# Two of three float16 products of a tile in one matmul of 512 columns, in a graph attention layer

## The edit

The values' low part lies right behind the high part, so the high weights meet both in one matmul of 512 columns, which fills a whole PSUM bank: columns 0 to 255 hold high x high, to which low x high is added, and columns 256 to 511 hold high x low. ScalarE copies the upper half to SBUF and VectorE adds the halves into `z`. To make room, the last feature's column now carries the divisor, and the weights of the other 255 have the last feature's weights subtracted; their sum with that feature's residual gives the mean. The residual's instruction also sums (`accum_out`), GpSimd makes the mean from it, ScalarE squares the centred values and sums them, and GpSimd goes on from there. The reduced weights are made once, at the start. The normalisation of a row tile moves one step later.

```diff
-        v = sb("v", [P, 2, NT, 2, D + 2], F16)
+        v = sb("v", [P, 2, NT, 2, D], F16)
...
-                    out, rows = acc[c % 2][:, 0:DV], slice(c * P, (c + 1) * P)
-                    pe.matmul(out, w_half[:, gpar, t, HIGH, rows], v[:, par, t, HI, 0:DV], start=(t == 0), stop=False)
-                    pe.matmul(out, w_half[:, gpar, t, HIGH, rows], v[:, par, t, LO, 0:DV], start=False, stop=False)
-                    mm = pe.matmul(out, w_half[:, gpar, t, LOW, rows], v[:, par, t, HI, 0:DV], start=False, stop=(t == NT - 1))
+                    rows, vt = slice(c * P, (c + 1) * P), v[:, par, t].rearrange("p k d -> p (k d)")
+                    pe.matmul(acc[c % 2][:], w_half[:, gpar, t, HIGH, rows], vt, start=(t == 0), stop=False)
+                    mm = pe.matmul(acc[c % 2][:, 0:D], w_half[:, gpar, t, LOW, rows], vt[:, 0:D],
+                                   start=False, stop=(t == NT - 1))
...
-                    wait(pe, y_ok, s - 1 + U0)
+                    wait(pe, z_ok, s - 1)
...
+            def upper_half(r):
+
+                act.wait_ge(acc_ps, r + 1 + A0)
+                wait(act, z_ok, r)
+                nc.scalar.activation(upper[:], acc[r % 2][:, D:2 * D], ACT.Copy).then_inc(up_ok, 1)
+
+            def squares(r):
+
+                slot, row, i = row_home(r)
+                act.wait_ge(mean_ok, r + 1)
+                wait(act, sq_ok, r)
+                nc.scalar.activation(sq[:], yb[:, slot, row], ACT.Square, bias=nmu[:, slot, row:row + 1],
+                                     accum_out=ssq[:, slot, row:row + 1]).then_inc(sq_ok, 1)
...
+                    if s > 0:
+                        upper_half(s - 1)
                     if at.xpose:
                         x_high(n + 1)
...
-                    if at.after_first:
-                        normalise(at)
+                    if s > 1:
+                        normalise(s - 2)
+                    if s > 0:
+                        squares(s - 1)
...
+                def halves(self):
+
+                    dve.wait_ge(up_ok, self.k)
+                    nc.vector.tensor_tensor(z[:], acc[self.i][:, 0:D], upper[:], ALU.add).then_inc(z_ok, 1)
...
-                    nc.vector.scalar_tensor_tensor(out=yb[:, self.slot, self.c], in0=acc[i][:, 0:D],
-                                                   scalar=rd[:, i:i + 1], in1=xr[:, self.slot, self.c],
-                                                   op0=ALU.mult, op1=ALU.add).then_inc(y_ok, 1)
-
-                def moments(self):
-                    wait(dve, y_ok, self.k + U0)
-                    self.st = link(nc.vector.bn_stats(st[:, self.i], yb[:, self.slot, self.c]))
-
-                def variance(self):
-                    wait(dve, dve_chain, self.st)
-
-                    nc.vector.memset(spare[:, 3:4], 0.0)
-                    nc.vector.bn_aggr(mv[:, self.slot, self.c], st[:, self.i]).then_inc(bn_ok, 1)
...
+                    nc.vector.scalar_tensor_tensor(out=yb[:, self.slot, self.c, 0:D1], in0=z[:, 0:D1],
+                                                   scalar=rd[:, i:i + 1], in1=xr[:, self.slot, self.c, 0:D1],
+                                                   op0=ALU.mult, op1=ALU.add,
+                                                   accum_out=sums[:, self.slot, self.c:self.c + 1]).then_inc(y_ok, 1)
...
-                                                          scalar=cq[:, c % 2, j:j + 1],
+                                                          scalar=words[:, (first + c) * TQ + j, 1:2],
```

More of the change, by code:

```diff
@@ L76, in gat_kernel @@
     QC = TQ * P
-    DV = D + 1
     NM = NX + D
+    D1 = D - 1
+    PM = NX + D1
     NG = NM + 2
@@ L110, in gat_kernel @@
         xr = sb("xr", [P, 2, R, D])
-        wt_hl = sb("wt_hl", [P, 2, KB, NM], F16)
+        wt_hl = sb("wt_hl", [P, 2, KB, PM], F16)
         xT = sb("xT", [P, 2, 2, KB, P], F16)
@@ L117, in gat_kernel @@
         down = sb("down", [P, 4, 2])
-        cq = sb("cq", [P, 2, TQ])
         rd = sb("rd", [P, 2])
-        st = sb("st", [P, 2, 6])
-        mv = sb("mv", [P, 2, R, 2])
-        ve = sb("ve", [P, 2])
+        sums = sb("sums", [P, 2, R])
+        nmu = sb("nmu", [P, 2, R])
+        ssq = sb("ssq", [P, 2, R])
+        ve = sb("ve", [P, 2, R])
         rs = sb("rs", [P, 2])
-        nm = sb("nm", [P, 2])
         nb = sb("nb", [P, 2])
+        sq = sb("sq", [P, D])
+        upper = sb("upper", [P, D])
+        z = sb("z", [P, D])
+        tot = sb("tot", [P, 2])
         code = sb("code", [P, 2, 2 * P], I32)
@@ L133, in gat_kernel @@
         ones = sb("ones", [P, P])
+        zeros = sb("zeros", [P, R, 1])
         g_st = sb("g_st", [P, 16])
@@ L175, in gat_kernel @@
         y_ok = sem("y_ok")
-        bn_ok = sem("bn_ok")
+        up_ok = sem("up_ok")
+        z_ok = sem("z_ok")
+        last_ok = sem("last_ok")
+        wp_ok = sem("wp_ok")
+        mean_ok = sem("mean_ok")
+        sq_ok = sem("sq_ok")
         rs_ok = sem("rs_ok")
@@ L207, in gat_kernel @@
         hi_chain = sem("hi_chain")
-        U0, A0, B0 = 2, 1, 1
+        U0, A0 = 2, 1
+        wp = yb[:, 1].rearrange("p r d -> p (r d)")[:, 0:KB * PM].rearrange("p (k o) -> p k o", k=KB)
         g_x = xg[:, 0, 0]
@@ L251, in __init__, with row_home @@
                 self.mask = self.s + 7 < STEPS
+        def row_home(r):
+            return r // R % 2, r % R, r % 2
         def x_home(X):
@@ L326, in group @@
                     if c == 1 and G < GROUPS - 1:
-                        wait(sp, bn_ok, G * 4 + B0)
+                        wait(sp, mean_ok, G * 4)
                         if G < 1:
@@ L375, in _ @@
                                     pattern=[[-1, P]], channel_multiplier=1).then_inc(ident_ok, 1)
-            pool.wait_ge(consts_ok, 13)
+            pool.wait_ge(consts_ok, 14)
             K = 3
@@ L394, in group @@
                         four_words(at.G + 4)
-                    i, s = c % 2, at.s
-                    wait(pool, bn_ok, s + 1 + B0)
-                    nc.gpsimd.tensor_tensor(ve[:, i:i + 1], mv[:, gpar, c, 1:2], consts[:, 0:1], ALU.add).then_inc(pool_chain, 1)
+                    slot, row, i = row_home(at.s)
+                    s = at.s
+                    if c == 0:
+                        wait(pool, xr_in[slot], 32 * b + 16 * gp + 16)
+                        wait(pool, stored[slot], 32 * b + 16 * gp + 16)
+                        nc.gpsimd.tensor_tensor(yb[:, slot, :, D1:D], xr[:, slot, :, D1:D], zeros[:], ALU.add).then_inc(last_ok, 1)
@@ new lines, in group @@
+                    wait(pool, y_ok, s + 1 + U0)
+                    nc.gpsimd.tensor_tensor(tot[:, i:i + 1], sums[:, slot, row:row + 1], xr[:, slot, row, D1:D],
+                                            ALU.add).then_inc(pool_chain, 1)
+                    wait(pool, last_ok, at.G + 1)
+                    wait(pool, pool_chain, s * K + 1)
+                    nc.gpsimd.tensor_tensor(nmu[:, slot, row:row + 1], tot[:, i:i + 1], consts[:, 2:3],
+                                            ALU.mult).then_inc(mean_ok, 1)
@@ L399, in group @@
+                    wait(pool, sq_ok, s + 1)
+                    nc.gpsimd.tensor_scalar(ve[:, slot, row:row + 1], ssq[:, slot, row:row + 1], 1.0 / D, LN_EPS,
+                                            ALU.mult, ALU.add).then_inc(pool_chain, 1)
                     wait(pool, o_ok, s - 1)
-                    wait(pool, pool_chain, s * K + 1)
-                    nc.gpsimd.tensor_tensor(rs[:, i:i + 1], ve[:, i:i + 1], consts[:, 1:2], ALU.pow).then_inc(pool_chain, 1)
                     wait(pool, pool_chain, s * K + 2)
-                    nc.gpsimd.tensor_tensor(nm[:, i:i + 1], mv[:, gpar, c, 0:1], rs[:, i:i + 1], ALU.mult).then_inc(pool_chain, 1)
+                    nc.gpsimd.tensor_tensor(rs[:, i:i + 1], ve[:, slot, row:row + 1], consts[:, 1:2], ALU.pow).then_inc(pool_chain, 1)
@@ L404, in group @@
+                    wait(pool, mean_ok, s + 1)
                     wait(pool, pool_chain, s * K + 3)
-                    nc.gpsimd.tensor_tensor(nb[:, i:i + 1], consts[:, 2:3], nm[:, i:i + 1], ALU.subtract).then_inc(rs_ok, 1)
+                    nc.gpsimd.tensor_tensor(nb[:, i:i + 1], nmu[:, slot, row:row + 1], rs[:, i:i + 1],
+                                            ALU.mult).then_inc(rs_ok, 1)
             for X in range(GN):
@@ L441, in project @@
                     for xp, wp in PARTS:
-                        mm = pe.matmul(ps_w[i][:, 0:NM], xT[:, i, xp, kb, :], wt_hl[:, wp, kb, :],
+                        mm = pe.matmul(ps_w[i][:, 0:PM], xT[:, i, xp, kb, :], wt_hl[:, wp, kb, :],
                                        start=(kb == 0 and xp + wp == 0), stop=(kb == KB - 1 and wp == 1))
@@ L550, in _ @@
         def _(act):
-            act.wait_ge(consts_ok, 13)
+            act.wait_ge(consts_ok, 14)
             nc.scalar.activation(spare[:, 0:1], consts[:, 0:1], ACT.Exp)
@@ L577, in values @@
                 act.wait_ge(dj_ok, n + 1)
```

(98 more changed lines are left out.)

## The computation

```python
Wh = einsum('bnd,od->bno', x, W)
s1, s2 = Wh @ a[:D, 0], Wh @ a[D:, 0]
e = leaky_relu(s1[:, :, None] + s2[:, None, :], 0.2)
e = where(adj > 0, e, -9e15)
h = softmax(e, axis=-1) @ Wh
y = x + h
out = (y - mean(y)) / sqrt(var(y) + 1e-5)     # over the 256 features
```

## Where the time went without the edit

| | |
|---|---|
| time, median of 3 runs | 852.57 us |
| the profiled execution's time | 851.57 us |
| its span in the profile | 849.8 us |
| TensorE busy (PE) | 822.0 us, 97% |
| weight loads (PEld) | 722.2 us, 85% |
| VectorE busy (DVE) | 769.8 us, 91% |
| ScalarE busy (ACT) | 538.6 us, 63% |
| GpSimd busy (POOL) | 161.1 us, 19% |
| chain that ended last | PE 92%, of it the three aggregation matmuls 79% |

### Its profile

How to read it: one execution, slowest core, us unless ns; L and a number is a source line. 1 busy time by engine, 2 the same in 40 slices (tenths; PEclk the granted TensorE clock), 3 DMA queues, 4 the chain that set the end, 5 groups by cost and what they waited for, 6 DMA issues and landing times.

```text
span 849.8 us, 19474 instructions
## 1 busy us (share of the span) xinstructions
PE 822.0 (97%) x7314; PEld 722.2 (85%) x7314; DVE 769.8 (91%) x2012; ACT 538.6 (63%) x776; POOL 161.1 (19%) x582
## 2 busy tenths in 40 slices
PE   6589999999999999999999999999999999999996
PEld 4478888888888888888888888888888888888885
DVE  4889999999999999989999999999999999999972
ACT  5677666676676666666766766666667667665411
POOL 0001212112121121121121121211211211112221
PEclk9899999999999999999999999999999999999999
DMA  9699999999899999999999899999999999899300
GB/s 313 204 214 319 274 226 207 251 275 260 206 231 232 240 262 263 228 204 238 240 269 258 247 233 214 226 247 274 258 220 232 211 247 238 242 239 233 120 26 26
DMA packets 139999, 194.28 MB, mean 229 GB/s; under 512 B 20992, under 2 KB 70400, under 8 KB 139904
## 3 DMA queue, kind: packets, MB, share of 16 engines
q1 hardware_dynamic: 106640, 176.18, 81.7%
q10 hardware_dynamic: 33264, 16.84, 7.2%
HBM read 176.16 MB, written 16.84 MB: 227 GB/s over the span
## 4 chain that ended last, share of the span: by engine, by line
PE 92%; DMA 2%; DVE 1%; ACT 0%; issue 0%; SPq 0%; ACTq 0%
PE acc L451 27%; PE acc L452 26%; PE acc L450 26%; PE ps_w L442 9%; PE ps_x L435 3%; DMA xr<-in_x 2%; PE ps_c L460 2%; DVE w L811 0%; ACT mask L594 0%; DVE ps_e L796 0%; DVE mask L774 0%; SPq L293 0%; DVE yb L739 0%; DVE code L782 0%; DVE in_range L890 0%
## 5 line engine op out<-in xcount | busy, mean ns | idle before, releaser
L451 PE MATMUL acc<-v,w 128*128 128x257 f16 x2048 | 562.6, 275 | 0.0
L450 PE MATMUL acc<-v,w 128*128 128x257 f16 x2048 | 558.2, 273 | 0.4 <-DVE w L811 0.4
L452 PE MATMUL acc<-v,w 128*128 128x257 f16 x2048 | 556.1, 272 | 0.0
L811 DVE SCALAR_TENSOR_TENSOR w<-s1r,cq,ps_e 128x512 f32<-128x512 f32 x512 | 346.3, 737 | 0.7 <-issue 0.2
L594 ACT ACTIVATE mask<-adj_q,consts 128x2048 uint8<-128x2048 int32 x126 | 327.1, 2596 | 6.7 <-DMA adj_q<-in_adj 4.1
L450 PEld LDWEIGHTS acc<-v,w 128*128 128x128 f16 x2048 | 198.3, 97 | 30.9 <-DVE w L811 0.7
L452 PEld LDWEIGHTS acc<-v,w 128*128 128x128 f16 x2048 | 201.9, 99 | 26.3
L451 PEld LDWEIGHTS acc<-v,w 128*128 128x128 f16 x2048 | 199.0, 97 | 25.7
L611 ACT ACTIVATE yb<-yb,nb,rs 128x256 f32<-128x256 f32 x128 | 76.9, 601 | 131.2 <-POOL nb L405 131.2
L565 ACT ACTIVATE xT<-ps_x 128x256 f16<-128x256 f32 x128 | 49.1, 384 | 132.8 <-PE ps_x L435 121.3
L398 POOL TENSOR_TENSOR ve<-mv,consts 128x1 f32<-128x1 f32 x128 | 24.6, 192 | 510.8 <-DVE mv L751 510.8
(11 more groups left out here) (63 smaller groups left out, 382.6 us busy)
## 6 DMA issues: line engine op xcount, KB each, us to landing
adj_q<-in_adj SPq DMA_DIRECT2D x128, 1024.0 KB, 11.8
xr<-in_x SPq DMA_DIRECT2D x33, 512.0 KB, 15.4
out_y<-yb ACTq DMA_DIRECT2D x32, 512.0 KB
xg<-in_x SPq DMA_DIRECT2D x31, 512.0 KB, 10.2
s1r<-s_rows SPq DMA_DIRECT2D x31, 256.0 KB, 9.4
s_rows<-words ACTq DMA_DIRECT2D x31, 2.0 KB
w_sb<-in_L_gnn_W SPq DMA_DIRECT2D x1, 256.0 KB, 2.9
a_sb<-in_L_gnn_a SPq DMA_DIRECT2D x1, 2.0 KB, 2.6
```

The source lines that it names most:

```text
L450: pe.matmul(out, w_half[:, gpar, t, HIGH, rows], v[:, par, t, HI, 0:DV], start=(t == 0), stop=False)
L451: pe.matmul(out, w_half[:, gpar, t, HIGH, rows], v[:, par, t, LO, 0:DV], start=False, stop=False)
L452: mm = pe.matmul(out, w_half[:, gpar, t, LOW, rows], v[:, par, t, HI, 0:DV], start=False, stop=(t == NT - 1))
L811: last = nc.vector.scalar_tensor_tensor(out=w[:, slot, c * TQ + j], in0=s1r[:, slot], scalar=cq[:, c % 2, j:j + 1], in1=edge_bytes[:, j * ...
```

## On the chip

Change in run time: -1.6%.

The kernel takes 838.45 us (median of 4 runs, 836.68 to 839.31) where it took 852.58 us beside it: 14.1 us less, a ratio of 0.9839 with a 95% interval of 0.9823 to 0.9855.

What follows compares the result with a forecast made beforehand. TensorE was taken to bound the steady stretch; fewer columns and instructions were to save about 0.08 us per row tile, 10 us in all, with about 2 us lost at beginning and end. Forecast 843 us, between 831 and 853.

Steps and rivals of the forecast that it cites:

- the aggregation matmuls' own spacing: Steady stretch, TensorE busy for all of 200 us: 48 matmuls of 257 columns take 5.32 us per row tile, 110.8 ns each.
- 3.7 ns "for each instruction": Aggregation matmuls: time beyond 107.1 ns of columns falls to each instruction; one fewer per source tile saves 16 x 3.7 ns per row tile.
- the three columns: Aggregation matmuls: 768 columns instead of 771 per source tile save 0.02 us per row tile, 2.6 us over 128 row tiles.
- Some 2 us: Beginning and end of the kernel: the rewritten weights and the longer last chain cost about 2 us.
- VectorE was to become shorter: VectorE loses batch statistics (418 + 177 ns) and a small copy, and gains one add near 420 ns.
- ScalarE to stay below TensorE: ScalarE gains a copy and squares, some 1 us per row tile, reaching 4.2 us in a step of 6.2.
- The way to the slow side: ScalarE's late copy delays VectorE's add, then TensorE's next row: 0.15 us per step, 864 us; slower by over 0.5%: chance 0.12.

## Looking back

### Why the prediction was right, and where its sum was off

**What bounds.** The prediction said that TensorE bounds the steady stretch and that the aggregation matmuls' own spacing decides. It does: TensorE is busy for 200 of 200 us before and after, and in every run the time followed the length of a row tile's matmuls. 843 us was forecast, between 831 and 853; 838.45 was measured, beside 852.58 before. (Its own sum, 852.6 - 10 + 2, gives 844.6.)

**The main cause.** A row tile is 128 output nodes, summed over 16 source tiles; weights and values are split into a high and a low float16 part, and each source tile took three matmuls (high x high, high x low, low x high). The aggregation's matmuls of one row tile went from 5.32 to 5.20 us, 128 x 0.12 = 15.4 us. Two thirds of that do not come from merging two matmuls into one, but from the 256 columns and the new place of the rows, which the merge needed. With three matmuls left as they were, but 256 columns instead of 257 (which leaves out the divisor's column, so that the output is not the reference's) and the rows of the values 576 instead of 516 bytes apart, a row tile took 5.24 us and the kernel 840.97 us beside 851.39: 10.4 us less. The merge itself is the last 0.04 us per row tile, 2.5 ns for one instruction less per source tile, 5.1 us; with the merge alone undone the kernel took 841.57 us, 3.1 us more than the kernel after.

**The step that was off.** The sum split 110.8 ns per matmul into 107.1 ns of columns at the full clock and 3.7 ns "for each instruction", so that one instruction less saved 16 x 3.7 ns per row tile, and the three columns only 0.02 us: 0.08 us and 10 us in all. Both terms were mis-sized, in opposite directions, so that the total came out as near as it did is in part luck. An instruction costs 2.5 ns and not 3.7, 5.1 us in all and not 7.6. The columns, with the place of the rows, which the sum had put at nothing, gave 10.2 us and not 2.6. At rows of 576 bytes, a matmul of 257 columns takes 110.0 ns and one of 256 takes 109.2: 0.8 ns, twice the column's 0.42. At rows of 516 bytes, the matmul of the high weights and the low values takes 113.4 ns; moving the rows alone to 576 bytes brought it to 110.0 ns and the kernel from 851.45 to 846.79 us. An average over three matmuls hid this: in the trace of the kernel before, the three differed by 4 ns with equal shapes.

The Trainium skill, "TensorE: Matmul & The Clock Gate", section "Back-to-back issue gap", gives columns / 2.4 + 2.5 ns from start to start for a matmul by itself at the full clock, and says that the formula over-counts at 512 columns in a stream of weight loads and matmuls. The kernel after is such a stream and agrees with the formula all the same: 215.8 and 109.1 ns measured for 512 and 256 columns, where it gives 215.8 and 109.2. The kernel before does not: three times 257 columns would be 328.8 ns, and 332.6 were measured.

**Beginning and end.** Some 2 us were set aside for the rewritten weights and the longer last chain. The weights cost nothing that shows: the first aggregation matmul started 47.9 us into the span before and 47.8 us after. The last chain cost 1.2 us: from the start of the last aggregation matmul to the end of the span 7.9 us became 9.1. With 1.9 us more of one early wait, which does not come back with the merge undone, 15.4 - 1.2 - 1.9 = 12.3 us, close to the 12.7 us between the two profiled spans.

**The other engines.** VectorE was to become shorter and ScalarE to stay below TensorE. VectorE's busy time fell from 769.8 to 757.9 us; ScalarE's rose from 538.6 to 628.2 us and it still waited 118.3 us for TensorE before its copies. The way to the slow side was ScalarE's copy arriving late, then VectorE's add, then TensorE's next row. Its first step came about: VectorE waited 41.2 us for the copy in all, up to 4.0 us at a time. The last did not: TensorE's waits hold none for the added halves.

**What stays open.** Which distance or boundary the rows must keep was not tried: 516 bytes are slow, 512 and 576 are not. Nor is it shown why the second matmul suffers and the others hardly do. The place of the row that it reads is not the whole of it: in the odd source tiles of the kernel before, the first matmul took 109.7 to 111.7 ns and the third, which reads the same row, 109.1 to 109.2. A distance to the next start may also be the next matmul's doing.

### What to carry to other kernels

Where TensorE is busy throughout, take the distance from one matmul's start to the next, for each line by itself, before crediting an instruction count: equal shapes with unequal distances point to where the operand lies. A spare column that makes a row 257 wide, and its padding to 516 bytes, cost here twice as much as the extra instruction that the change was built to remove; padding the rows is one number in a declaration and gave 4.7 us alone.

### What the runs showed of the hardware

- With float16 rows 516 bytes apart, the second matmul of each triple, which reads the low row, took 113.4 ns at 257 columns, against 110.0 ns at rows of 576 bytes. At 256 columns it took 113.3 ns in the odd source tiles and 108.8 in the even ones, against 109.2 in both at 576 bytes; the low row starts 12 bytes past a multiple of 16 in the odd tiles and 4 past in the even ones, counted from the start of the values' buffer.
- The 257th column cost 0.8 ns per matmul in rows of 576 bytes (110.0 against 109.2 ns). This is not a fixed price: in rows of 516 bytes the third matmul took 109.2 ns with 257 columns.
- Averaged by source tile, the distances of the runs with 256 columns in rows of 516 bytes gather at 108.3, 109.2 and 113.3 ns, with little between; 257 columns in rows of 576 bytes took 110.0 in all but the first of a row tile. So a column more or less, 0.42 ns by the difference of 512 and 256 columns, can show as nothing or as 0.8 ns; why is not shown.
- Loading the same weights twice in succession cost nothing beyond the instruction: with 256 columns in rows of 576 bytes the second matmul took 109.2 ns, like its neighbours, while a weight load took 98 ns.
